# The chunked layer's weights and its first norm, prepared inside the FFN before it

## The chip, the cores and the metric

The kernel runs on one core of one Trainium2 chip. The metric is the device time of one execution of the whole program, in microseconds (us), as the median of several runs. Engines are called PE (matmul), DVE (vector), ACT (scalar, activations), POOL (GpSimd) and SP (the queue that issues the DMAs).

## The reference, cut to what matters

Two transformer-like layers work on x of shape 16 x 512 x 256 (16 batch elements). Layer 0 is softmax attention and an FFN, layer 1 is causal linear attention and a linear map. Each of the four starts with a layer norm, scaled and shifted per batch element, and ends with a gated residual.

```
h = _layernorm(x, axis=-1) * (1 + cb) + sb
x = x + gb * _L0_ffn_ref(h, ...)            # FFN, 256 -> 1024 -> 256
...
h = _layernorm(x, axis=-1) * (1 + ca) + sa
x = x + ga * _L1_attn_ref(h, L1_attn_w_attn, L1_attn_w_proj)
...
qkv = x @ w_attn                            # w_attn 256 x 768, w_proj 256 x 256
q = jax.nn.elu(to_tbhd(q)) + 1.0
k = jax.nn.elu(to_tbhd(k)) + 1.0
y = _linear_attention(q, k, v)
return y @ w_proj
```

## The kernel before

The program is four phases in a row: softmax attention (names `soft_`), FFN (`ffn_`, ahead of it `comp_`, which composes its weights), chunked linear attention (`lin_`), linear map (`out_`). Between two phases x goes through DRAM (`x_after`). Each phase holds its tiles in a `Memory`. When a `Memory` is left, all engines meet at a barrier, the semaphores are cleared, and they meet again. So no instruction of the chunked phase starts before the last store of the FFN has landed.

In a phase each engine has its own instruction stream, and `bodies` runs it over batch elements b = -1, 0, 1, then a hardware loop over pairs of elements, then the last ones up to b = 16. An engine's order is the order in which the code is written; semaphores tie the engines together. fp32 accuracy is kept by splitting each matmul operand into a high and a low part (`hi`, `lo`) of type fp32r, with three matmuls for each product.

**The FFN (L1494).** Body b holds eight steps j. In each, PE multiplies one up tile and one down tile, ACT applies the gelu (L1550), and DVE splits the result with a cast (L1572) and a subtraction (L1574). Beside that, body b prepares the norm of element b + 1: its statistics on DVE at j = 0, the power on POOL, the normalising on ACT at j = 2, and the split of h on DVE at j = 5. In body 15 there is no element 16 to prepare. Body 16 only finishes the last two down tiles and the residual: `gated` (DVE L130), `add` (POOL L137), store (SP L141).

**The start of the chunked phase (L743).** SP loads x of element 0 (`lin_ln_x`, L168) and the four weight matrices into `lin_stage` (L836). DVE computes the statistics of element 0 (L179 to L198, with the power on POOL, L194), splits the weights (L980, L984), then reduces `own` into `parity` (L987), for which it waits until POOL has made the constants `own` and `tri` (L863 to L872). Only then does its body -1 begin: statistics of element 1 (slots 6 to 12), then the split of h of element 0 (slots 12 and 13, L244 and L246). ACT normalises element 0 (L212) and modulates it (L225); PE transposes between the two (L218). PE's first product, q and k of element 0 (L1142), waits for the split of h and for five steps of the split weights:

```
if part == 0:
    e.wait_ge(norm.s["h_lo_done"], C * (bb + 1))
    if isinstance(bb, int) and bb == 0:
        e.wait_ge(s["w_split"], 5)
```

The `lin_ln_x` tile is one buffer. Its load for element b waits until element b - 1 has been normalised. POOL, in the before, first computes the power of element 0 and waits for it, and only then starts the constants.

Of the kernel before, what the change touches and what calls it, by code (L numbers as in the profile page):

```python
# [16 lines left out]
ALU = mybir.AluOpType  # L17
# [7 lines left out]
P = 128  # L25
D = 256
# [223 lines left out]
class Weights:  # L250


    def __init__(self, m, w_in):
        self.w_in = w_in
        self.parts = [m.sb(f"w_{part}", [P, 4, C, D], F32R) for part in ("hi", "lo")]
        self.s = {name: m.sem(name) for name in ("w_loaded", "w_hi_done", "w_split")}

    def load(self, e, stage):
        for i in range(4):
            e.dma_start(stage(i), self.w_in[i].rearrange("(c p) n -> p c n", p=P)).then_inc(self.s["w_loaded"], 16)  # L260

    def split(self, e, stage):
        hi, lo = self.parts
        e.wait_ge(self.s["w_loaded"], 64)
        for i in range(4):
            e.tensor_copy(hi[:, i], stage(i)).then_inc(self.s["w_hi_done"], 1)
            e.wait_ge(self.s["w_hi_done"], i + 1)
            e.tensor_tensor(lo[:, i], stage(i), hi[:, i].bitcast(F32), ALU.subtract).then_inc(self.s["w_split"], 1)


def softmax_phase(nc, m, n, x_in, x_out, weights, norm, gates, consts):
# [471 lines left out]

def chunked_phase(nc, m, n, x_in, x_out, w_in, gates, consts, mods):

    k = consts  # L750
    CHUNKS = 3
    wt = [m.sb(f"w_{part}", [P, 4, C, D], F32R) for part in ("hi", "lo")]
    stage = m.sb("stage", [P, 4, C, D])
    qT = m.sb("qT", [P, C, S])
    kT = m.sb("kT", [P, C, S])
    km = m.sb("km", [P, 2, C, S])
# [4 lines left out]
    own = m.sb("own", [P, CHUNKS, 2, 4, 32])  # L761
    parity = m.sb("parity", [P, 2])
    tri = m.sb("tri", [P, P])
    norm = Norm(m, x_in, k, *mods, copies=1)
    h = norm.h[0]
    oT = m.sb("oT", [P, 2, S])
    rec = m.sb("rec", [P, T * 4])
# [10 lines left out]
    pv = m.ps("pv")  # L778
    gen = [m.ps(f"gen{i}") for i in range(3)]

    names = """w_loaded w_hi_done w_split ones_set parity_set xres_loaded gate_loaded stored qk_ready v_ready kn_ready kv_ready st_ready
# [48 lines left out]
    with nc.Block() as block:  # L830

        @block.sync
        def _(e):
            norm.load(e, 0)
            for i in range(4):
                e.dma_start(stage[:, i], w_in[i].rearrange("(c p) n -> p c n", p=P)).then_inc(s["w_loaded"], 16)  # L836

            def store(b):
                e.wait_ge(s["x_done"], 2 * (b + 1))
                e.dma_start(x_out[b], xres[:]).then_inc(s["stored"], 16)  # L840

# [12 lines left out]
            bodies(e, n, body)  # L854
            store(n - 1)
            e.wait_ge(s["stored"], 16 * n)

        @block.gpsimd
        def _(e):
            norm.rsqrt(e, 0)  # L860
            e.wait_ge(norm.s["rstd_done"], 1)

            e.memset(own[:], 1.0).then_inc(s["ones_set"], 1)  # L863
            e.memset(tri[:], 1.0).then_inc(s["ones_set"], 1)
            e.wait_ge(s["ones_set"], 2)
# [37 lines left out]
        @block.scalar  # L903
        def _(e):
            def body(b, par, half_b):
                if isinstance(b, int) and b == -1:
                    for t in range(T):
                        norm.normalise(e, 0, t)
                for slot_ in range(SLOTS):
                    if slot_ in (20, 21, 22, 23) and valid(b + 2, n):  # L910
                        norm.normalise(e, b + 2, slot_ - 20)
# [52 lines left out]

        @block.vector
        def _(e):
            norm.all_statistics(e, 0)

            e.wait_ge(s["w_loaded"], 64)
            done = 0  # L970
            for i in range(4):
                src, parts = [stage[:, i]], [[wt[z][:, i]] for z in range(2)]
                if i == 2:

                    view = stage[:, i].rearrange("p k (c a e x) -> p (k c) a e x", c=C, a=4, e=2)
                    src = [view[:, :, :, ev, :] for ev in range(2)]
                    views = [wt[z][:, i].rearrange("p k (c e a x) -> p (k c) e a x", c=C, a=4, e=2) for z in range(2)]
                    parts = [[views[z][:, :, ev] for ev in range(2)] for z in range(2)]
                for x, hi in zip(src, parts[0]):
                    e.tensor_copy(hi, x).then_inc(s["w_hi_done"], 1)  # L980
                    done += 1
                e.wait_ge(s["w_hi_done"], done)
                for x, hi, lo in zip(src, *parts):
                    e.tensor_tensor(lo, x, hi.bitcast(F32), ALU.subtract).then_inc(s["w_split"], 1)  # L984
# [91 lines left out]
        def _(e):  # L1076
# [48 lines left out]
            def shared(what, part, bb, bank):  # L1125
# [7 lines left out]
                if what == "qk":  # L1133
                    which, c = part % 2, part // 2
                    if part == 0:
                        e.wait_ge(norm.s["h_lo_done"], C * (bb + 1))
                        if isinstance(bb, int) and bb == 0:
                            e.wait_ge(s["w_split"], 5)
                    first = True
                    for a, z in PASSES:  # L1140
                        for kc in range(C):
                            mm = e.matmul(bank[:], wt[a][:, which, kc, c * P:(c + 1) * P], h[z][:, kc, :],  # L1142
                                          start=first, stop=(a, z, kc) == (*PASSES[-1], C - 1))
                            first = False
                    mm.then_inc(s["qk_ready"], 1)
# [345 lines left out]
                        multiply(f, i * RING + r, r, False)  # L1491


def ffn_phase(nc, m, n, x_in, x_out, w_ab, picked, gates, consts, mods):  # L1494
# [6 lines left out]
    res = Stream(m, x_in, x_out, gates)  # L1501
    norm = Norm(m, res, consts, *mods, copies=2)
    RING = 4
    g32 = m.sb("g32", [P, 2, S])
    g = [m.sb(f"g_{part}", [P, RING, S], F32R) for part in ("hi", "lo")]
    up = [m.ps(f"up{i}") for i in range(2)]
# [5 lines left out]
    with nc.Block() as block:  # L1512

        @block.sync
        def _(e):
            res.load(e, 0, 0, 0)
            res.load_gates(e)

            def body(b, par, half_b):
                if valid(b + 2, n):  # L1520
                    res.load(e, b + 2, par, half_b + 1)
                if valid(b - 1, n):
                    res.store(e, b - 1)

            bodies(e, n, body)
            e.wait_ge(res.s["stored"], 16 * n)

        @block.gpsimd
        def _(e):
            def body(b, par, half_b):  # L1530
                if valid(b + 1, n):
                    norm.rsqrt(e, b + 1)
                if valid(b - 1, n):
                    res.add(e, b - 1, 0)
                    res.add(e, b - 1, 1)

            bodies(e, n, body)

        @block.scalar
        def _(e):  # L1540
            def body(b, par, half_b):
                for j in range(FT):
                    if j == 2 and valid(b + 1, n):
                        for t in range(T):
                            norm.normalise(e, b + 1, t)
                    if valid(b, n):
                        e.wait_ge(s["up_ready"], FT * b + j + 1)

                        since(e, s["g_lo_done"], FT * b + j - 1)
                        e.activation(g32[:, j % 2, :], up[j % 2][:], ACT.Gelu_apprx_tanh).then_inc(s["gelu_done"], 1)  # L1550
                    if j == 5 and valid(b + 1, n):
                        for c in range(C):
                            norm.modulate(e, b + 1, c, hT[c])

            bodies(e, n, body)

        @block.vector
        def _(e):
            def body(b, par, half_b):
                for j in range(FT):  # L1560
                    if j == 0 and valid(b + 1, n):
                        res.loaded(e, 1 - par, half_b + par)
                        norm.all_statistics(e, b + 1)
                    if j == 2 and valid(b - 1, n):
                        for part in range(2):
                            e.wait_ge(s["down_ready"], FT * b)
# [227 lines left out]
def program(nc, a, out):  # L1794
# [5 lines left out]
    with Memory(nc, "top") as top:  # L1800
# [10 lines left out]
        with Memory(nc, "soft") as m:  # L1811
# [4 lines left out]
        with Memory(nc, "ffn") as m:  # L1816
            ffn_phase(nc, m, n, mid[0], mid[1], ((a["a1"], a["b1"]), (a["a2"], a["b2"])), picked, gates[1], consts,
                      pair(0, 1))
        with Memory(nc, "lin") as m:
            chunked_phase(nc, m, n, mid[1], mid[2], a["w_attn1"], gates[2], consts, pair(1, 0))  # L1820
# [32 lines left out]
```

## Time and profile before

| what | value |
|---|---|
| median of 3 runs | 2161.93 us (2161.39 to 2167.58) |
| the profiled execution, its own time | 2175.35 us |
| its span in the trace | 2173.6 us |
| PE busy | 1905.8 us, 88% of the span |
| DVE, ACT, POOL busy | 66%, 49%, 23% |
| mean granted TensorE clock | 0.949 of full speed |

The span is the time from the first to the last instruction of the one execution that was profiled. That execution took 13.4 us longer than the median of the runs without a profile, so differences are worked out inside the trace and then taken off the median.

### The profile page before, as it was taken

To read this page: it belongs to the slowest core of one execution; us is meant where nothing else is said; L and a number is where in the kernel's file an instruction comes from. 1 tells how busy PE (TensorE), PEld (TensorE's weight loads), DVE (VectorE), ACT (ScalarE), POOL (GpSimd) and SP (SyncE) were. 2 spreads that over 40 slices of the span, in tenths; PEclk is the share of its full clock that TensorE was granted. 3 is DMA by queue.
4 is the path that set the end of the run, shared out by engine and by line. 5 is a ranking of instruction groups with operands and counts; after the bars stand their busy time and mean duration, and the time that the engine had idled before them with its cause. 6 is when DMAs were issued, how large, how long until landed. Compare 5 with 4: busy or idle time off the path is not lost. (4 is left out here: it accounts for less than half of the span.)

```text
span 2173.6 us, 50791 instructions
## 1 busy us (share of the span) xinstructions
PE 1905.8 (88%) x16538; PEld 1547.2 (71%) x16538; DVE 1440.7 (66%) x4213; ACT 1067.6 (49%) x2001; POOL 504.7 (23%) x723
## 2 busy tenths in 40 slices
PE   5799999998999999859799999968989988899466
PEld 4567667676766776548699999957877877787365
DVE  4578778787877887535466666645765756565487
ACT  1366566665666665524333333325545544554265
POOL 2322222222222222200011111121222222222133
PEclk9899999999999999979899999988999999999798
DMA  2444444443444444269411111111112121111233
GB/s 99 84 83 98 87 94 96 92 100 83 101 91 95 92 87 84 60 144 200 131 40 39 58 39 39 39 59 33 53 46 65 33 65 33 65 55 46 105 135 125
DMA packets 81179, 172.31 MB, mean 79 GB/s; under 512 B 19341, under 2 KB 31078, under 8 KB 80742
## 3 DMA queue, kind: packets, MB, share of 16 engines
q1 hardware_dynamic: 78950, 169.41, 30.4%
q8 instruction: 108, 1.77, 0.3%
q10 hardware_dynamic: 2048, 0.53, 0.1%
q14 instruction: 73, 0.60, 0.1%
HBM read 85.39 MB, written 33.62 MB: 55 GB/s over the span
## 5 line engine op out<-in xcount | busy, mean ns | idle before, releaser
L557 DVE CUSTOM_DVE_ANT_0 soft_nat<-soft_nat,soft_neg_mask 128x512 f32<-128x512 f32 (+3 forms) x1024 | 479.2, 515 | 146.9 <-PE soft_nat L632 134.8
L484 ACT ACTIVATE soft_pT<-soft_st 128x512 f32<-128x512 f32 x640 | 375.3, 598 | 322.5 <-PE soft_st L647 320.3
L462 POOL TENSOR_SCALAR_AFFINE_SELECT soft_pT<-soft_pT 128x256 f32<-128x256 f32 (+1 forms) x384 | 177.7, 485 | 619.2 <-ACT soft_pT L484 579.3
L647 PE MATMUL soft_st<-soft_pack 97*128 97x512 f32 (+3 forms) x1024 | 292.8, 348 | 25.8 <-DMA soft_pack<-soft_mrow 24.0
L632 PE MATMUL soft_nat<-soft_pack 96*128 96x512 f32 (+3 forms) x1024 | 282.0, 337 | 13.7 <-DVE soft_mcol L557 10.1
L632 PEld LDWEIGHTS soft_nat<-soft_pack 96*128 96x128 f32 x1024 | 176.0, 193 | 59.3 <-issue 28.6
L647 PEld LDWEIGHTS soft_st<-soft_pack 97*128 97x128 f32 x1024 | 167.6, 193 | 50.2 <-DMA soft_pack<-soft_mrow 44.0
L1550 ACT ACTIVATE ffn_g<-ffn_up 128x512 f32<-128x512 f32 x128 | 76.5, 598 | 222.6 <-PE ffn_up L1593 222.0
L661 PE MATMUL soft_pv<-soft_pT,soft_vaug 128*32 128x512 f32 (+3 forms) x2048 | 166.0, 442 | 1.5 <-ACT soft_oT L499 1.5
L893 POOL TENSOR_SCALAR_AFFINE_SELECT lin_pT<-lin_pT 128x512 f32<-128x512 f32 x128 | 78.8, 637 | 338.1 <-ACT lin_pT L918 338.1
L1006 DVE TENSOR_TENSOR lin_pT<-lin_st,lin_tri 128x512 f32<-128x512 f32 x128 | 82.3, 684 | 94.5 <-PE lin_st L1087 93.0
L557 DVE DVE_READ_ACCUMULATOR2_ANT soft_mcol<- 128x1 f32 x1024 | 143.8, 140 | 0.0
L1606 PE MATMUL ffn_down<-ffn_w_hi,ffn_g_hi 128*128 128x256 f32 x512 | 143.1, 280 | 0.0
L1606 PE MATMUL ffn_down<-ffn_w_lo,ffn_g_hi 128*128 128x256 f32 x512 | 142.9, 279 | 0.0
L1606 PE MATMUL ffn_down<-ffn_w_hi,ffn_g_lo 128*128 128x256 f32 x512 | 142.6, 278 | 0.0
L661 PEld LDWEIGHTS soft_pv<-soft_pT,soft_vaug 128*32 128x32 f32 x2048 | 54.0, 109 | 102.7 <-issue 98.7
L1572 DVE CAST ffn_g_hi<-ffn_g 128x512 fp32r<-128x512 f32 x128 | 58.9, 460 | 90.1 <-ACT ffn_g L1550 89.5
L1574 DVE TENSOR_TENSOR ffn_g_lo<-ffn_g,ffn_g_hi 128x512 fp32r<-128x512 f32 x128 | 103.2, 806 | 4.4
L1087 PE MATMUL lin_st<-lin_qT,lin_km 32*128 32x128 f32 x2048 | 82.7, 295 | 24.4 <-issue 24.4
L194 POOL TENSOR_TENSOR ffn_ln_rstd<-ffn_ln_veps,top_minus_half 128x4 f32<-128x4 f32 x16 | 16.3, 1017 | 376.3 <-DVE ffn_ln_veps L190 376.3
L1606 PEld LDWEIGHTS ffn_down<-ffn_w_hi,ffn_g_hi 128*128 128x128 f32 x512 | 96.3, 188 | 5.6
L1606 PEld LDWEIGHTS ffn_down<-ffn_w_lo,ffn_g_hi 128*128 128x128 f32 x512 | 96.1, 188 | 5.8
(235 smaller groups left out, 4369.0 us busy)
## 6 DMA issues: line engine op xcount, KB each, us to landing
soft_pack<-soft_split SPq DMA_DIRECT2D x768, 64.0 KB, 2.3
soft_ln_x<-in_x SPq DMA_DIRECT2D x16, 512.0 KB, 3.7
soft_xres<-in_x SPq DMA_DIRECT2D x16, 512.0 KB, 3.9
x_after<-soft_xres SPq DMA_DIRECT2D x16, 512.0 KB, 2.6
comp_raw<-in_b SPq DMA_DIRECT2D x32, 256.0 KB, 4.8
comp_raw<-in_a SPq DMA_DIRECT2D x32, 256.0 KB, 4.5
ffn_x<-x_after SPq DMA_DIRECT2D x16, 512.0 KB, 3.9
x_after<-ffn_x SPq DMA_DIRECT2D x16, 512.0 KB, 2.9
```

The lines of the kernel that those rows point to most:

```text
L462: e.affine_select(out=part, in_=part, pattern=[[0, part.shape[1]], [1, P]], compare_op=ALU.is_ge, fill=0.0, base=0, channel_multiplier=-1) ...
L484: e.activation(dst, bank[:], ACT.Exp, scale=float(HD) ** -0.5).then_inc(s[f"exp{i}_done"], 1)
L557: mm = e.tensor_tensor_reduce(bank[:, at:at + keys], bank[:, at:at + keys], neg_mask[:, S - keys:S], 1.0, LOWEST, ALU.add, ALU.max, cols[: ...
L632: mm = e.matmul(bank[:, at:at + keys], pack[0:MAX_ROW, 0, hd, P * t:P * t + P], pack[0:MAX_ROW, 1, hd, 0:keys], start=(i == 0), stop=True, ...
L647: mm = e.matmul(bank[:, at:at + S - P * t], pack[0:rows, 1, hd, P * t:P * t + P], pack[0:rows, 0, hd, P * t:S], start=True, stop=True, ski ...
L661: mm = e.matmul(pv[32 * hd:32 * hd + 32, P * j:S], vaug[par][:, j, 4 * G + hd, :], pT[G % 2][:, sl, at:at + S - P * j], start=(j == 0), st ...
L893: e.affine_select(out=rows, in_=rows, pattern=[[0, T], [1, P]], compare_op=ALU.is_ge, fill=0.0, base=0, channel_multiplier=-1).then_inc(s[ ...
L1006: e.tensor_tensor(pT[part % 2][:, i, :].rearrange("p (t x) -> p t x", t=T), st[i][:].rearrange("p (t x) -> p t x", t=T), tri[:].rearrange( ...
L1087: mm = e.matmul(st[a][:, cols], km[rows, ev, c, cols], qT[rows, c, cols], start=True, stop=True, tile_position=(32 * a, 0), skip_group_che ...
L1550: e.activation(g32[:, j % 2, :], up[j % 2][:], ACT.Gelu_apprx_tanh).then_inc(s["gelu_done"], 1)
L1574: e.tensor_tensor(g[1][:, j % RING, :], g32[:, j % 2, :], g[0][:, j % RING, :].bitcast(F32), ALU.subtract).then_inc(s["g_lo_done"], 1)
L1606: mm = e.matmul(bank[:, t % 2 * D:(t % 2 + 1) * D], g[z][:, j % RING, t * P:(t + 1) * P], w2[a][:, j, :], start=(i == 0 and j == 0 and t % ...
```

## The change

The weights' tiles and the norm's tiles of the chunked phase are now allocated in a `Memory` that encloses the FFN's. The staging tile belongs to the FFN. In the FFN's body 1, SP issues the four weight loads, waits until the first store has landed, and loads x of element 0 of the chunked phase. In body 15, DVE computes that element's statistics at j = 0 and splits one weight matrix at each of j = 3, 4, 5, 6; POOL computes the power; ACT normalises at j = 2. The chunked phase then starts with its constants and the transposes.

```
 class Weights:
+    def split_piece(self, e, stage, i):
+        src, parts = [stage(i)], [[self.parts[z][:, i]] for z in range(2)]
...
+        e.wait_ge(self.s["w_loaded"], 64)
+        for x, hi in zip(src, parts[0]):
+            e.tensor_copy(hi, x).then_inc(self.s["w_hi_done"], 1)
+        e.wait_ge(self.s["w_hi_done"], self.split_by[i])
+        for x, hi, lo in zip(src, *parts):
+            e.tensor_tensor(lo, x, hi.bitcast(F32), ALU.subtract).then_inc(self.s["w_split"], 1)
 chunked_phase:
         def _(e):                                  # sync
-            norm.load(e, 0)
-            for i in range(4):
-                e.dma_start(stage[:, i], w_in[i].rearrange("(c p) n -> p c n", p=P)).then_inc(s["w_loaded"], 16)
         def _(e):                                  # gpsimd
-            norm.rsqrt(e, 0)
-            e.wait_ge(norm.s["rstd_done"], 1)
         def body(b, par, half_b):                  # scalar
-                if isinstance(b, int) and b == -1:
-                    for t in range(T):
-                        norm.normalise(e, 0, t)
         def _(e):                                  # vector
-            norm.all_statistics(e, 0)
-            e.wait_ge(s["w_loaded"], 64)
-            for i in range(4):
...
 ffn_phase:
+    stage = m.sb("stage", [P, 4, C, D])
             def body(b, par, half_b):              # sync
+                if isinstance(b, int) and b == 1:
+                    next_weights.load(e, lambda i: stage[:, i])
+                    e.wait_ge(res.s["stored"], 16)
+                    next_norm.load(e, 0)
             def body(b, par, half_b):              # gpsimd
+                if isinstance(b, int) and b == n - 1:
+                    next_norm.rsqrt(e, 0)
             for j in range(FT):                    # scalar
+                    if j == 2 and isinstance(b, int) and b == n - 1:
+                        for t in range(T):
+                            next_norm.normalise(e, 0, t)
             for j in range(FT):                    # vector
+                    if j == 0 and isinstance(b, int) and b == n - 1:
+                        next_norm.all_statistics(e, 0)
+                    if j in (3, 4, 5, 6) and isinstance(b, int) and b == n - 1:
+                        next_weights.split_piece(e, lambda i: stage[:, i], j - 3)
```

The line numbers of the changed kernel differ from those above. On DVE, the start of the chunked phase stands in the kernel before as follows (the two branches are the jump into the new phase):

```order
L965 UNCONDITIONAL_BRANCH
L179 BN_STATS lin_ln_stats<-lin_ln_x 128x6 x4
L188 BN_AGGR lin_ln_mv<-lin_ln_stats 128x2 x4
L190 TENSOR_SCALAR lin_ln_veps<-lin_ln_mv 128x4
L198 SCALAR_TENSOR_TENSOR lin_ln_nmr<-lin_ln_mv,lin_ln_rstd 128x4
L980 CAST lin_w_hi<-lin_stage 128x512
L984 TENSOR_TENSOR lin_w_lo<-lin_stage,lin_w_hi 128x512
```

and, after the rest of the split weights, goes on with `parity`. Of the changed kernel the same place, from the FFN's last instructions on:

```order
L130 TENSOR_TENSOR ffn_gated<-ffn_down,ffn_gate 128x512 x2
L1496 UNCONDITIONAL_BRANCH
L967 UNCONDITIONAL_BRANCH
L970 TENSOR_REDUCE lin_parity<-lin_own 128x2
L179 BN_STATS lin_ln_stats<-lin_ln_x 128x6 x4
L244 CAST lin_ln_h_hi<-lin_ln_h 128x512
L246 TENSOR_TENSOR lin_ln_h_lo<-lin_ln_h,lin_ln_h_hi 128x512
```

All that stood ahead of `parity` has left the phase; the statistics that still stand behind it are those of element 1. On POOL, before, from the FFN's last instructions to the constants (L66 clears the semaphores):

```order
L137 TENSOR_TENSOR ffn_x<-ffn_x,ffn_gated 128x512 x6
L1512 UNCONDITIONAL_BRANCH
L66 ISA
L858 UNCONDITIONAL_BRANCH
L194 TENSOR_TENSOR lin_ln_rstd<-lin_ln_veps,top_minus_half 128x4
L863 MEMSET lin_own 128x768
L864 MEMSET lin_tri 128x128
L866 AFFINE_SELECT lin_tri<-lin_tri 128x128
L872 AFFINE_SELECT lin_own<-lin_own 128x256 x6
```

and of the changed kernel:

```order
L137 TENSOR_TENSOR ffn_x<-ffn_x,ffn_gated 128x512 x2
L194 TENSOR_TENSOR lin_ln_rstd<-lin_ln_veps,top_minus_half 128x4
L137 TENSOR_TENSOR ffn_x<-ffn_x,ffn_gated 128x512 x4
L1496 UNCONDITIONAL_BRANCH
L66 ISA
L866 UNCONDITIONAL_BRANCH
L868 MEMSET lin_own 128x768
L869 MEMSET lin_tri 128x128
L871 AFFINE_SELECT lin_tri<-lin_tri 128x128
L877 AFFINE_SELECT lin_own<-lin_own 128x256 x6
```

The power of element 0 has moved between the adds of the FFN, and the constants come first in the chunked phase. In the FFN's body 15, DVE now holds, at j = 3, 4 and 5 (one cast and one subtraction of g, then a weight matrix):

```order
L1567 CAST ffn_g_hi<-ffn_g 128x512
L1569 TENSOR_TENSOR ffn_g_lo<-ffn_g,ffn_g_hi 128x512
L275 CAST lin_w_hi<-ffn_stage 128x512
L278 TENSOR_TENSOR lin_w_lo<-ffn_stage,lin_w_hi 128x512
L1567 CAST ffn_g_hi<-ffn_g 128x512
L1569 TENSOR_TENSOR ffn_g_lo<-ffn_g,ffn_g_hi 128x512
L275 CAST lin_w_hi<-ffn_stage 128x512
L278 TENSOR_TENSOR lin_w_lo<-ffn_stage,lin_w_hi 128x512
L1567 CAST ffn_g_hi<-ffn_g 128x512
L1569 TENSOR_TENSOR ffn_g_lo<-ffn_g,ffn_g_hi 128x512
L275 CAST lin_w_hi<-ffn_stage 128x4x64 x2
L278 TENSOR_TENSOR lin_w_lo<-ffn_stage,lin_w_hi 128x4x64 x2
```

There the before has the pairs of g alone.

## Rows read from the trace of the kernel before

**Rows 1.** Windows: stretch, its us, each engine's busy us, granted clock, DMA share, GB/s

```profile
1410.00:1430.00 20.00, 20.00 (x134) 18.19 (x133) 11.01 (x20) 5.64 (x9) 2.02 (x2) 1.00 0.00 1
...
1446.40:1450.00 3.60, 0.08 (x1) 0.00 (x0) 1.29 (x2) 0.00 (x0) 2.48 (x2) 1.00 0.00 0
...
1470.40:1473.90 3.50, 3.50 (x8) 2.79 (x9) 0.55 (x6) 0.55 (x1) 1.01 (x1) 0.50 0.00 0
...
1480.00:1488.00 8.00, 7.22 (x73) 5.90 (x72) 2.25 (x3) 1.68 (x3) 1.23 (x2) 0.57 0.16 62
```

**Rows 2.** PE in order of time: start, us, engine, line, what, count, idle before

```profile
1444.92 0.28 PE L1606 MATMUL ffn_down<-ffn_w_hi,ffn_g_hi 128*128 128x256 f32 x1
...
1446.20 0.27 PE L1606 MATMUL ffn_down<-ffn_w_hi,ffn_g_lo 128*128 128x256 f32 x1
1462.66 1.97 PE L218 MATMUL lin_gen<-top_ident,lin_ln_n 128*128 128x128 f32 x8 [16.18 <-ACT lin_ln_n L212]
1470.38 1.22 PE L1142 MATMUL lin_gen<-lin_ln_h_hi,lin_w_hi 128*128 128x512 f32 x2 [5.76 <-DVE lin_ln_h_lo L246]
```

**Rows 3.** SP in order of time, the last store and the first load

```profile
1449.80 0.34 SPq L141 DMA_DIRECT2D x_after<-ffn_x  x1
1453.74 0.34 SPq L168 DMA_DIRECT2D lin_ln_x<-x_after  x1
```

**Rows 4.** DVE in order of time at the start of the chunked phase

```profile
1457.07 1.40 DVE L179 BATCH_NORM_STATS2 lin_ln_stats<-lin_ln_x 128x6 f32<-128x256 f32 x4 [9.27 <-DMA lin_ln_x<-x_after]
...
1460.42 0.96 DVE L980 CAST lin_w_hi<-lin_stage 128x512 fp32r<-128x512 f32 x1
...
1465.78 0.79 DVE L984 TENSOR_TENSOR lin_w_lo<-lin_stage,lin_w_hi 128x512 fp32r<-128x512 f32 x1
1466.50 0.41 DVE L987 TENSOR_REDUCE lin_parity<-lin_own 128x2 f32<-128x256 f32 x1
1466.83 1.39 DVE L179 BATCH_NORM_STATS2 lin_ln_stats<-lin_ln_x 128x6 f32<-128x256 f32 x4
...
1469.64 0.69 DVE L246 TENSOR_TENSOR lin_ln_h_lo<-lin_ln_h,lin_ln_h_hi 128x512 fp32r<-128x512 f32 x1
```

**Rows 5.** POOL in order of time, the constants

```profile
1460.36 0.74 POOL L863 MEMSET lin_own<- 128x768 f32 x1
1461.04 0.48 POOL L864 MEMSET lin_tri<- 128x128 f32 x1
1461.60 0.66 POOL L866 TENSOR_SCALAR_AFFINE_SELECT lin_tri<-lin_tri 128x128 f32<-128x128 f32 x1
1462.33 3.72 POOL L872 TENSOR_SCALAR_AFFINE_SELECT lin_own<-lin_own 128x256 f32<-128x256 f32 x6
```

**Rows 6.** The line of the six selects: duration ns min/median/max, first and last start

```profile
L872 POOL TENSOR_SCALAR_AFFINE_SELECT lin_own<-lin_own x6: 499/515/765, 1462.3 to 1465.5; 128x256 f32<-128x256 f32 x6
```

**Rows 7.** A select of the softmax phase, in order of time

```profile
65.59 0.29 POOL L436 TENSOR_SCALAR_AFFINE_SELECT soft_neg_mask<-soft_neg_mask 128x128 f32<-128x128 f32 x1
```

**Rows 8.** SP and POOL in order of time at the start of the last phase

```profile
2032.07 0.35 SPq L118 DMA_DIRECT2D out_x<-x_after  x1
...
2032.08 0.53 POOL L1676 MEMSET out_bias_rows<- 128x512 f32 x1 [4.10 <-POOLq L67]
2032.54 0.20 POOL L1677 MEMSET out_pick<- 128x128 f32 x1
```

**Rows 9.** ACT in order of time, the two modulations and the table load

```profile
1463.81 1.63 ACT L225 ACTIVATE lin_ln_h<-lin_gen,top_mods 128x512 f32<-128x512 f32 x2 [1.20 <-PE lin_gen L218]
1465.46 1.28 ACT L930 ACT_TABLE_LOAD   x1
```

**Rows 10.** DVE in order of time in the FFN's body 15

```profile
1429.59 1.67 DVE L1574 TENSOR_TENSOR ffn_g_lo<-ffn_g,ffn_g_hi 128x512 fp32r<-128x512 f32 x1
...
1442.94 0.43 DVE L1572 CAST ffn_g_hi<-ffn_g 128x512 fp32r<-128x512 f32 x1 [1.65 <-ACT ffn_g L1550]
1443.41 0.69 DVE L1574 TENSOR_TENSOR ffn_g_lo<-ffn_g,ffn_g_hi 128x512 fp32r<-128x512 f32 x1
```

**Rows 11.** Waits of 1600 to 1975 us: who for whom, total, times, longest

```profile
PE lin_st L1087 <- issue: 24.4, 10, 2.9
```

More of the change, by code:

```diff
@@ L250, with __init__ @@
 class Weights:
-    def __init__(self, m, w_in):
-        self.w_in = w_in
+    def __init__(self, m, w_in, by_parity=()):
+        self.w_in, self.by_parity = w_in, by_parity
         self.parts = [m.sb(f"w_{part}", [P, 4, C, D], F32R) for part in ("hi", "lo")]
         self.s = {name: m.sem(name) for name in ("w_loaded", "w_hi_done", "w_split")}
+        self.split_by = []
+        for i in range(4):
+            self.split_by.append((self.split_by[-1] if i else 0) + (2 if i in by_parity else 1))
     def load(self, e, stage):
@@ L260, in load @@
             e.dma_start(stage(i), self.w_in[i].rearrange("(c p) n -> p c n", p=P)).then_inc(self.s["w_loaded"], 16)
+    def split_piece(self, e, stage, i):
+        src, parts = [stage(i)], [[self.parts[z][:, i]] for z in range(2)]
+        if i in self.by_parity:
+            view = stage(i).rearrange("p k (c a e x) -> p (k c) a e x", c=C, a=4, e=2)
+            src = [view[:, :, :, ev, :] for ev in range(2)]
+            views = [self.parts[z][:, i].rearrange("p k (c e a x) -> p (k c) e a x", c=C, a=4, e=2) for z in range(2)]
+            parts = [[views[z][:, :, ev] for ev in range(2)] for z in range(2)]
+        e.wait_ge(self.s["w_loaded"], 64)
[4 more added lines that the diff above has]
+            e.tensor_tensor(lo, x, hi.bitcast(F32), ALU.subtract).then_inc(self.s["w_split"], 1)
     def split(self, e, stage):
-        hi, lo = self.parts
-        e.wait_ge(self.s["w_loaded"], 64)
         for i in range(4):
-            e.tensor_copy(hi[:, i], stage(i)).then_inc(self.s["w_hi_done"], 1)
-            e.wait_ge(self.s["w_hi_done"], i + 1)
-            e.tensor_tensor(lo[:, i], stage(i), hi[:, i].bitcast(F32), ALU.subtract).then_inc(self.s["w_split"], 1)
+            self.split_piece(e, stage, i)
 def softmax_phase(nc, m, n, x_in, x_out, weights, norm, gates, consts):
@@ L742, in _, with chunked_phase @@
             bodies(e, n, body)
-def chunked_phase(nc, m, n, x_in, x_out, w_in, gates, consts, mods):
+def chunked_phase(nc, m, n, x_in, x_out, weights, norm, gates, consts):
     k = consts
     CHUNKS = 3
-    wt = [m.sb(f"w_{part}", [P, 4, C, D], F32R) for part in ("hi", "lo")]
-    stage = m.sb("stage", [P, 4, C, D])
+    wt = weights.parts
     qT = m.sb("qT", [P, C, S])
@@ L763, in chunked_phase @@
     tri = m.sb("tri", [P, P])
-    norm = Norm(m, x_in, k, *mods, copies=1)
     h = norm.h[0]
@@ L779, in chunked_phase @@
     gen = [m.ps(f"gen{i}") for i in range(3)]
-    names = """w_loaded w_hi_done w_split ones_set parity_set xres_loaded gate_loaded stored qk_ready v_ready kn_ready kv_ready st_ready
+    names = """ones_set parity_set xres_loaded gate_loaded stored qk_ready v_ready kn_ready kv_ready st_ready
         pv_ready nrm_ready aT_ready o_ready ex_done low_done feat_done km_done kn_done v_done sums_done copied_dve copied_act
@@ L966, in _ @@
         def _(e):
-            norm.all_statistics(e, 0)
-            e.wait_ge(s["w_loaded"], 64)
-            done = 0
-            for i in range(4):
[L972 to L984, printed above, removed]
             e.wait_ge(s["ones_set"], 9)
@@ L1137, in shared @@
                         if isinstance(bb, int) and bb == 0:
-                            e.wait_ge(s["w_split"], 5)
+                            e.wait_ge(weights.s["w_split"], 5)
                     first = True
@@ L1491, in _, with ffn_phase @@
                         multiply(f, i * RING + r, r, False)
-def ffn_phase(nc, m, n, x_in, x_out, w_ab, picked, gates, consts, mods):
+def ffn_phase(nc, m, n, x_in, x_out, w_ab, picked, gates, consts, mods, next_weights, next_norm):
     w1 = [m.sb(f"w1_{part}", [P, C, F], F32R) for part in ("hi", "lo")]
@@ L1815, in program @@
             softmax_phase(nc, m, n, a["x"], mid[0], weights, norm, gates[0], consts)
-        with Memory(nc, "ffn") as m:
-            ffn_phase(nc, m, n, mid[0], mid[1], ((a["a1"], a["b1"]), (a["a2"], a["b2"])), picked, gates[1], consts,
-                      pair(0, 1))
         with Memory(nc, "lin") as m:
-            chunked_phase(nc, m, n, mid[1], mid[2], a["w_attn1"], gates[2], consts, pair(1, 0))
+            weights, norm = Weights(m, a["w_attn1"], by_parity=(2,)), Norm(m, mid[1], consts, *pair(1, 0), copies=1)
+            with Memory(nc, "ffn") as own:
+                ffn_phase(nc, own, n, mid[0], mid[1], ((a["a1"], a["b1"]), (a["a2"], a["b2"])), picked, gates[1], consts,
+                          pair(0, 1), weights, norm)
+            chunked_phase(nc, m, n, mid[1], mid[2], weights, norm, gates[2], consts)
         with Memory(nc, "out") as m:
```

## The prediction

> **What bounds the kernel now.** I read the windows over the border between the FFN and the chunked phase first. In the FFN, PE is busy 20.00 of 20.00 us at full clock, so nothing there can be late without PE showing it, and nothing that other engines do there costs time while PE stays full. Then from 1446.4 us it stops [rows 1]. The PE rows say for how long: its last down matmul starts at 1446.20, the eight transposes of the chunked phase come at 1462.66, and the first product of q and k at 1470.38 [rows 2]. Between 1446.5 and 1470.4 PE does 2 us of work. This gap of 23.9 us is what the change can act on. Its first part it cannot touch: the last residual, the store, issued at 1449.80, its landing and the barriers, until SP issues the first load of the new phase at 1453.74 [rows 3]. I call 1453.74 the start.
>
> The DVE rows show what fills the rest. The load lands and the statistics of element 0 start at 1457.07; the split of the weights runs from 1460.42 to 1466.57 (1465.78 + 0.79); then `parity` at 1466.50, the statistics of element 1 at 1466.83, and two casts and subtractions of h, the last ending at 1470.33 (1469.64 + 0.69), 0.05 before PE starts [rows 2, 4]. So the chain that ends last is: load, statistics, split of weights, `parity`, statistics of element 1, split of h. From `parity`'s start to PE's first product it is 1470.38 - 1466.50 = 3.88 us, and that piece stays as it is.
>
> **What the change does, term by term.**
>
> *Removed from the chain:* the wait for the load (1453.74 to 1457.07), the statistics and the power of element 0 (to 1460.42) and the split of the weights (6.15 us). If nothing else held `parity`, DVE could start it at once. It waits for something else, though: POOL's constants. Before, these took from 1460.36 to 1466.05 (1462.33 + 3.72), and were done 0.45 us ahead of `parity` [rows 4, 5]. They were hidden behind the split of the weights with almost nothing to spare. That cover is gone, and they are what is late next.
>
> *When can POOL begin?* Before, it computed the power of element 0 first. Now the first memset is its first instruction. At the start of the last phase, where POOL also has a memset first, that starts at 2032.08, 0.01 after SP's first DMA at 2032.07 [rows 8]. So 1453.75.
>
> *How long do the constants take?* As they ran before: 1466.05 - 1460.36 = 5.69 us. That is the upper bound. But they ran beside the split of the weights, and now DVE has nothing to do there. Rows of the same operations without such company: a 128x128 memset takes 0.20 us against 0.48 here (0.28 less), a 128x128 select 0.29 against 0.66 (0.37 less) [rows 5, 7, 8]. Of the six selects the longest took 0.765 and the median 0.515 [rows 6]; six at 0.515 with the present gap of 0.07 are 3.44 us instead of 3.72 (0.28 less). Together 0.93 less: 4.76 us, done at 1458.51. I take the lower value, because two of its three parts are rows of the same operation at the same size. The DVE rows show the other side of it: a subtraction of g in the FFN that takes 0.69 us takes 1.67 in the step where POOL adds [rows 10].
>
> The Trainium skill ("SBUF — State Buffer", "Who interferes with whom") says that a DVE instruction with two SBUF inputs contends with a GpSimd instruction that reads SBUF, and not with one that only writes. By that rule the selects speed up, as their rows say; a memset would be slowed by the casts alone. By the rule the sum is the 4.76 us, without it the 5.69.
>
> *Added in its place:* DVE starts `parity` about 0.04 after POOL: 1458.55 (1459.48 with the upper bound). Then the unchanged 3.88 us: the first product at 1462.43 (1463.36). Against 1470.38 that is 7.95 us earlier (7.0). I take 7.9.
>
> *Is anything later than DVE in that piece?* The statistics of element 1 need its load, now SP's first instruction in the phase. Landing as late after issue as before, 1457.07 - 1453.74 = 3.33 us, it is there at 1457.07 and DVE asks for it at about 1458.9: covered by 1.8 us. The split of h needs the transposes and the modulations. From the first transpose to the end of the second modulation it is 1465.44 - 1462.66 = 2.78 us [rows 2, 9]; starting at 1453.8 that ends at 1456.6, and DVE asks at about 1460.3: covered by 3.7 us. ACT's table load of 1.28 us still falls before its first exponential.
>
> *Moved into the FFN:* statistics, power and normalising of element 0 stand in body 15 where every other body has those of its next element, and PE is full in those bodies too. The split of the weights is new work: one matrix at each of j = 3 to 6. A cast of 0.43 and a subtraction of 0.69 need 1.12 us, and DVE sits idle 1.65 us before each cast of g in this body [rows 10]. The third matrix is split in four instructions and may take up to 1.9 us; it overruns by 0.25 us, and the next step gives that back. PE needs the last split of g, which ended at 1444.10 (1443.41 + 0.69), for its last down tile at 1444.92 [rows 2, 10]: another 0.8 us to spare. Cost 0. If that cover failed wholly, the 6.15 us of the split would come back as time.
>
> *Moved on SP:* five DMAs and one wait for a store in body 1. Queued behind them is the load of element 4, which DVE wants two bodies later. The store lands some 3 us after its issue (1449.80 to below 1453.74 at the end of the phase). Cost 0.
>
> *The clock.* PE's clock was at 0.50 when it began its first products, and full after 1473.9; a second low stretch followed inside 1480 to 1488 [rows 1]. Before, an idle stretch, 2 us of transposes and again 5.8 us of idle time stood ahead of the products; now 7.3 us, the same transposes, and 6.6 us. I take the same climb after the first product. What a whole further low stretch costs I estimate from the window of 1480 to 1488: a mean of 0.57 over 8 us is 6.9 us at half clock, so at most 3.4 us of matmul time lost.
>
> **The sum.** 7.9 us off the gap. In the profiled execution 2175.35 - 7.9 = 2167.4; its span runs from 2173.6 to 2165.7. That execution is 13.4 us above the median of the runs, for reasons that the change doesn't touch, so the forecast is 2161.93 - 7.9 = **2154.0**.
>
> **The rivals.**
>
> 1. *A late start of POOL or DVE.* The engines jump into new code, and POOL's first instructions, which used to wait for DVE anyway, are on the chain now. At the back edge of the chunked loop PE stands idle with nothing to wait for, 24.4 us in 10 stalls, the longest 2.9 [rows 11]. The same before POOL's first memset takes 2.9 of the 7.9: 5.0 us, 2156.9. The start of the last phase speaks against it (0.01 us). The Trainium skill ("Runtime: NRT & Kernel Launch", "Instruction fetch mechanics") says that a taken branch to a page that isn't held stalls until it is fetched; by that a stall is possible at each such jump. Chance 0.14.
> 2. *The load of element 1 is the gate, POOL isn't.* Then DVE begins the statistics of element 1 at 1457.07, and from there it is 1470.38 - 1466.83 = 3.55 us to the product [rows 2, 4]: 1460.6, 9.8 us earlier, 2152.1. POOL would have to make the constants in under 3.3 us, while the six selects alone need 3.3. Chance 0.04.
> 3. *The split of the weights lengthens the FFN.* If the 6.15 us came back, 1.8 us of gain were left: 2160.2. The 1.65 us of idle time in each step speak against it. Chance 0.05.
> 4. *Slower.* The stalls at the chunked loop's back edge grow, because code ahead of it moved. There are five back edges with two stalls each; one more stall of 2.9 us at each is 14.5 us, less 7.9 is 6.6 slower: 2168.5. It decides from 1.6 us for each edge on. Against it: PE's instructions are the same in number and order, and those on DVE only change places ahead of the loop. Chance 0.05.
> 5. *One low stretch of the clock more than before* in most runs: 7.9 - 3.4 = 4.5 us, 2157.4. Chance 0.06; one less would give 2150.6.
>
> The forecast holds 0.66. Its own range is 2152.5 to 2155.5 (7.0 us from the upper bound of the constants, and a us for the clock). For 8 times in 10 I add rivals 1 and 5 on one side and 2 on the other: 2151.0 to 2158.5. About 0.3%, 6.5 us, is what a measurement of this kernel tells from no change. Faster: the forecast nearly whole, and rival 2, 0.67. Same: rivals 1, 3 and 5 and a rest of the forecast, 0.27. Slower: rival 4 and what I have not seen, 0.06.
>
> **What would show it.** In the profile after, PE should stand between its last down matmul and the first product of q and k for about 16.0 us instead of 23.9, with eight transposes at once after the start. DVE should wait in `parity` for POOL's last select; the selects should take near 0.5 us each, the memset of `tri` 0.20. `lin_w_hi` and `lin_w_lo` should lie in body 15 with PE still full. I would be wrong if POOL's first memset starts later than SP's first DMA, if the load and not POOL releases DVE, or if PE has gaps in body 15.

## The result and the profile after

Over 22 runs of each, the changed kernel took 2161.95 us (median), the kernel before 2167.81. The two medians differ by 5.9 us. The ratio, which leaves out one run of the changed kernel in a slower state (2182.76 us), is 0.9968, with a 95% interval of 0.9955 to 0.9981: 6.9 us faster, between 4.1 and 9.8. A second series, 12 runs of the changed kernel, gave 0.9970 (0.9952 to 0.9988). The forecast ratio was 2154.0 / 2161.93 = 0.9963, inside both intervals. The forecast time was 7.95 us too low, and 3.45 us outside its range. Of the 7.95 us, 5.9 are the kernel before: its median over 22 runs lies that much above the one of the three runs shown first. The other 2.0 are the difference between the 7.9 us forecast and the 5.9 us between the medians.

The profiled execution of the changed kernel had a span of 2161.2 us. Its windows, with the columns of [rows 1], over the FFN's body 15 and after the first product of the chunked phase:

```profile
1420.00:1440.00 20.00, 20.00 (x138) 18.36 (x137) 14.46 (x26) 5.55 (x11) 2.74 (x2) 1.00 0.07 27
1456.00:1460.80 4.80, 4.76 (x11) 3.81 (x12) 1.72 (x8) 0.60 (x1) 1.02 (x1) 0.50 0.00 0
1461.00:1481.00 20.00, 15.55 (x239) 12.88 (x238) 10.15 (x21) 12.13 (x22) 2.46 (x4) 1.00 0.08 28
```

PE is as full in the FFN as before, with the split of the weights now beside it. The FFN isn't longer either: from its first load to PE's last down matmul it is 387.5 us here (386.9 in a second trace, e8), and 387.7 in the kernel before (386.3 in e1). The clock after the first product stayed at half for 4.8 us or more, where it was 3.5 in [rows 1]; the second low stretch of [rows 1] is missing here. A second trace of the kernel before, taken later (e1 below), looks like the changed kernel in both points, so the change isn't what made the difference:

```profile
1461.10:1466.00 4.90, 4.87 (x12) 3.82 (x13) 1.72 (x8) 0.60 (x1) 1.01 (x1) 0.50 0.00 0
1466.00:1486.00 20.00, 15.58 (x235) 12.97 (x236) 9.88 (x20) 12.13 (x22) 2.46 (x4) 0.99 0.09 28
```

PE in order of time (start, us, engine, line, what, count, idle before), to be held against [rows 2]:

```profile
1440.10 0.28 PE L1603 MATMUL ffn_down<-ffn_w_hi,ffn_g_lo 128*128 128x256 f32 x1
1447.60 1.94 PE L218 MATMUL lin_gen<-top_ident,lin_ln_n 128*128 128x128 f32 x8 [7.22 <-PEq L67]
1456.04 1.22 PE L1125 MATMUL lin_gen<-lin_ln_h_hi,lin_w_hi 128*128 128x512 f32 x2 [6.50 <-DVE lin_ln_h_lo L246]
```

From the start of the last down matmul to the first product it is 15.94 us; in [rows 2] it was 24.18. The gap lost 8.2 us. SP's first load shows the start of the phase ([rows 3] has the same two):

```profile
1443.69 0.34 SPq L141 DMA_DIRECT2D x_after<-ffn_x  x1
1447.55 17.93 SPq L168 DMA_DIRECT2D lin_ln_x<-x_after  x2
```

POOL in order of time, against [rows 5]:

```profile
1447.56 0.74 POOL L868 MEMSET lin_own<- 128x768 f32 x1 [3.89 <-POOLq L67]
1448.23 0.20 POOL L869 MEMSET lin_tri<- 128x128 f32 x1
1448.51 0.29 POOL L871 TENSOR_SCALAR_AFFINE_SELECT lin_tri<-lin_tri 128x128 f32<-128x128 f32 x1
1448.87 3.03 POOL L877 TENSOR_SCALAR_AFFINE_SELECT lin_own<-lin_own 128x256 f32<-128x256 f32 x6
1451.96 1.96 POOL L882 MEMSET lin_vaug<- 128x1024 f32 x2
```

It starts 0.01 us after SP and is done with the constants 4.34 us later, where the same instructions took 5.69. DVE, against [rows 4], waits for exactly that (the bracket names the releaser), and then runs the piece that the forecast kept:

```profile
1451.93 0.42 DVE L970 TENSOR_REDUCE lin_parity<-lin_own 128x2 f32<-128x256 f32 x1 [10.23 <-POOL lin_own L877]
1452.27 1.39 DVE L179 BATCH_NORM_STATS2 lin_ln_stats<-lin_ln_x 128x6 f32<-128x256 f32 x4
1453.58 0.61 DVE L244 CAST lin_ln_h_hi<-lin_ln_h 128x512 fp32r<-128x512 f32 x1
1454.23 0.69 DVE L246 TENSOR_TENSOR lin_ln_h_lo<-lin_ln_h,lin_ln_h_hi 128x512 fp32r<-128x512 f32 x1
1454.84 0.42 DVE L244 CAST lin_ln_h_hi<-lin_ln_h 128x512 fp32r<-128x512 f32 x1
1455.29 0.69 DVE L246 TENSOR_TENSOR lin_ln_h_lo<-lin_ln_h,lin_ln_h_hi 128x512 fp32r<-128x512 f32 x1
```

In body 15 the third weight matrix, the longest of the four, lies between two steps of g like this:

```profile
1431.70 0.69 DVE L1569 TENSOR_TENSOR ffn_g_lo<-ffn_g,ffn_g_hi 128x512 fp32r<-128x512 f32 x1
1432.31 0.49 DVE L275 CAST lin_w_hi<-ffn_stage 128x256 fp32r<-128x256 f32 x2
1432.83 0.76 DVE L278 TENSOR_TENSOR lin_w_lo<-ffn_stage,lin_w_hi 128x256 fp32r<-128x256 f32 x2
1434.04 0.43 DVE L1567 CAST ffn_g_hi<-ffn_g 128x512 fp32r<-128x512 f32 x1 [0.45 <-ACT ffn_g L1543]
```

0.45 us of idle time is left even there, and the next step still waits for ACT.

### The profile page after: what moved, and what is told of

Same layout as the page of the kernel before. It is cut to its first block and busy times, and to the rows that moved or that the text cites. A ratio compares the mean times of both kernels' runs of the same rounds, so it can differ in the third digit from the quotient of the medians.

```text
span 2161.2 us, 50791 instructions
## 1 busy us (share of the span) xinstructions
PE 1901.3 (88%) x16538; PEld 1542.8 (71%) x16538; DVE 1439.4 (67%) x4213; ACT 1066.0 (49%) x2001; POOL 502.1 (23%) x723
## 5 line engine op out<-in xcount | busy, mean ns | idle before, releaser
L661 PE MATMUL soft_st<-soft_pack 97*128 97x512 f32 (+3 forms) x1024 | 291.4, 347 | 23.9 <-DMA soft_pack<-soft_mrow 22.1
L646 PEld LDWEIGHTS soft_nat<-soft_pack 96*128 96x128 f32 x1024 | 175.5, 193 | 58.2 <-issue 26.8
L1070 PE MATMUL lin_st<-lin_qT,lin_km 32*128 32x128 f32 x2048 | 82.2, 293 | 25.5 <-issue 25.5
```

Source lines behind the costliest of these rows:

```text
L646: mm = e.matmul(bank[:, at:at + keys], pack[0:MAX_ROW, 0, hd, P * t:P * t + P], pack[0:MAX_ROW, 1, hd, 0:keys], start=(i == 0), stop=True, ...
L661: mm = e.matmul(bank[:, at:at + S - P * t], pack[0:rows, 1, hd, P * t:P * t + P], pack[0:rows, 0, hd, P * t:S], start=True, stop=True, ski ...
L1070: mm = e.matmul(st[a][:, cols], km[rows, ev, c, cols], qT[rows, c, cols], start=True, stop=True, tile_position=(32 * a, 0), skip_group_che ...
```

## The experiments

Two theories stood. *The gate theory*, that of the prediction: from the start of the chunked phase PE waits for DVE, DVE for POOL's constants, and those were slowed by the split of the weights. *The size theory*: PE was held by the DVE work itself, so what counts is how many us of it are moved. And one step, the level of 2161.93 us from which the gain was taken, was in doubt by itself.

What is read from each trace are three starts: PE's last down matmul, SP's first load of the chunked phase, and PE's first product of q and k. The table gives the time from SP's first load to the first product, and, for what lies outside the change, when the FFN's first load is issued and the time from the first product to SP's first load of the last phase.

| kernel | first load to first product | FFN's first load at | first product to last phase |
|---|---|---|---|
| before | 16.64 | 1058.5 | 561.7 |
| changed | 8.49 | 1052.6 | 562.6 |
| e1, before again | 16.64 | 1050.7 | 566.5 |
| e2, norm alone moved | 10.22 | 1051.5 | 562.9 |
| e3, weights alone moved | 15.77 | 1050.7 | 564.2 |
| e4, constants 4 us later | 12.54 | 1051.4 | 565.5 |
| e5, split of h first | 4.85 | 1048.4 | 563.0 |
| e6, also constants in the FFN | 4.25 | 1050.1 | 563.1 |
| e7, only constants in the FFN | 7.01 | 1048.9 | 565.7 |
| e8, changed again | 8.50 | 1055.1 | 562.5 |

**e1, the kernel before against itself.** No edit.

> This is the kernel before, unchanged, timed against itself. It measures how far a median of this kernel moves by itself. The step in doubt is the one that took the 2161.93 us of three runs as the level from which 7.9 us are subtracted. If that level was a low draw (theory), the ratio here is 1.000, single times spread over 10 us and more, and medians lie nearer 2168 than 2162. If the level is firm and the change really gained less than its gap (rival), single times stay within 3 us of 2162.

The ratio was 0.9997 (0.9977 to 1.0018), with 12 runs from 2164.25 to 2178.19 us, median 2171.69. The kernel before, in the same rounds and those of later runs, had medians of 2170.30 (17 runs) and 2169.75 (27 runs). So 2161.93 was a low draw, and the rival, times within 3 us of 2162, falls. The table shows where at least part of the spread comes from: all ten traces run the same code up to the FFN, and its first load comes between 1048.4 and 1058.5 us. The chunked phase after the first product varies by 4.8 us more. In both kernels the first product followed SP's first load at the same distance within 0.01 us.

**e2, the norm alone moved.** The staging tile lies in the outer `Memory` here, so that the chunked phase can read it.

```
 ffn_phase, vector:
-                    if j in (3, 4, 5, 6) and isinstance(b, int) and b == n - 1:
-                        next_weights.split_piece(e, lambda i: stage[:, i], j - 3)
 chunked_phase, vector:
+            weights.split(e, lambda i: stage[:, i])
             e.wait_ge(s["ones_set"], 9)
```

> Loads and norm of element 0 stay in the FFN; the split of the weights is back at the start of the chunked phase, ahead of parity. Read is the time from SP's first load of the phase to PE's first product of q and k: 16.64 us before, 8.49 after. Theory (DVE's order and POOL's constants set it): the split takes its 6.1 us from the start, POOL's constants run beside it and take 5.7 us as before, both end together, then 3.9 to 4.1 us: 10.1 to 10.3 us. Rival (the constants were short after the change for another reason than DVE's idle time): the selects keep their 0.5 us and the memset of tri 0.20. Rival on the size (all of the split comes back): 8.49 + 6.1 = 14.6 us.

It was 10.22 us. DVE and POOL at the start of the phase, in order of time:

```profile
1445.22 1.12 DVE L275 CAST lin_w_hi<-lin_stage 128x512 fp32r<-128x512 f32 x1 [5.89 <-PEq L67]
...
1450.89 0.69 DVE L278 TENSOR_TENSOR lin_w_lo<-lin_stage,lin_w_hi 128x512 fp32r<-128x512 f32 x1
1451.50 0.41 DVE L971 TENSOR_REDUCE lin_parity<-lin_own 128x2 f32<-128x256 f32 x1
```

```profile
1445.18 0.74 POOL L868 MEMSET lin_own<- 128x768 f32 x1 [3.89 <-POOLq L67]
1445.86 0.21 POOL L869 MEMSET lin_tri<- 128x128 f32 x1
1446.14 0.35 POOL L871 TENSOR_SCALAR_AFFINE_SELECT lin_tri<-lin_tri 128x128 f32<-128x128 f32 x1
1446.56 4.02 POOL L877 TENSOR_SCALAR_AFFINE_SELECT lin_own<-lin_own 128x256 f32<-128x256 f32 x6
1450.64 2.12 POOL L882 MEMSET lin_vaug<- 128x1024 f32 x2
```

The split takes 6.4 us and is the gate; the constants are done 0.9 us before `parity`. The six selects take 4.02 us beside it, and 3.03 us alone. Moving the split of the weights, 4.7 us of DVE work in the changed kernel's body 15 or 6.4 here, is worth 10.22 - 8.49 = 1.73 us. The size theory falls. The rival on the constants named two signs, and they part: the selects are slow again, which speaks against it, but the memset of `tri` was 0.21, not 0.48, although a cast ran beside it. Here it was the cast that gave way, 1.12 us instead of 0.42; in [rows 4, 5] the cast took 0.96 and the memset 0.48. So the constants took 5.40 us in all, not the 5.7 expected, and ended ahead of the split, not with it.

**e3, the weights alone moved.**

```
 chunked_phase:
+            norm.load(e, 0)                          # sync, first
+            norm.rsqrt(e, 0)                         # gpsimd, ahead of the constants
+            e.wait_ge(norm.s["rstd_done"], 1)
+            norm.all_statistics(e, 0)                # vector, ahead of parity
```

and the matching lines taken out of the FFN, with the four `normalise` back at the head of ACT's body -1.

> Only loads and split of the weights are in the FFN; load, statistics, power and normalising of element 0 are back at the start of the chunked phase. Theory: the constants start behind the power again, 6.6 us after the start, take 4.4 us with an idle DVE beside them, then 4.0 us: 15.0 us from the first load to the first product, so this half of the change brings 1.6 us alone. Rival (the split of the weights was what held PE, and moving it brings its whole 6.1 us): 10.5 us.

15.77 us, 0.8 more than the theory said, and far from 10.5. DVE in order of time shows the 0.8:

```profile
1451.06 0.16 DVE L198 SCALAR_TENSOR_TENSOR lin_ln_nmr<-lin_ln_mv,lin_ln_rstd 128x4 f32<-128x4 f32 x1 [1.13 <-POOL lin_ln_rstd L194]
1455.47 0.42 DVE L979 TENSOR_REDUCE lin_parity<-lin_own 128x2 f32<-128x256 f32 x1 [4.25 <-POOL lin_own L882]
1456.85 1.41 DVE L179 BATCH_NORM_STATS2 lin_ln_stats<-lin_ln_x 128x6 f32<-128x256 f32 x4 [0.96 <-DMA lin_ln_x<-x_after]
```

With the norm in the phase, the load of element 1 waits for the one `lin_ln_x` buffer: SP issues it at 1453.36, once ACT has normalised element 0, and it lets DVE go on 3.49 us later. It is the next gate, 0.96 us after `parity`. So of the 8.15 us that the trace gained before the first product (16.64 - 8.49), the split alone brings 0.87, load and norm alone 6.42; the last 0.86 come only with both.

**e4, the constants made later.**

```
+            for i in range(4):
+                e.memset(vaug[i % 2]..., 1.0).then_inc(s["spare"], 1)
+                e.wait_ge(s["spare"], i + 1)
             e.memset(own[:], 1.0).then_inc(s["ones_set"], 1)
```

> The changed kernel, with four more memsets on POOL ahead of the constants (each 0.95 us and 0.05 of gap, 4.0 us). Theory (POOL's constants are what DVE and so PE wait for): the first product comes 4.0 us later, 12.5 us after the first load. Rival (the load of element 1, landing about 3.3 us after its issue, or another wait is the gate): it stays near 8.5 us.

12.54 us, 4.05 more than 8.49. POOL is the gate, us for us:

```profile
1453.97 0.42 DVE L973 TENSOR_REDUCE lin_parity<-lin_own 128x2 f32<-128x256 f32 x1 [14.29 <-POOL lin_own L880]
```

**e7, the constants made in the FFN.** `own` and `tri` lie in the outer `Memory`, and POOL makes them in the FFN's body 1 after its adds (for room, half of the staging shares a tile with the norm):

```
 ffn_phase, gpsimd:
+                if isinstance(b, int) and b == 1:
+                    make_masks(e, *masks)
```

> The changed kernel, the constants made in the FFN's body 1, DVE's order as in the changed kernel. Theory: the load of element 1 is late next. It lands 2.9 to 3.3 us after its issue, then 3.6 us from the statistics to the product: 6.5 to 6.9 us from the first load to the first product. Rival (POOL was not the gate): 8.5 us.

7.01 us: POOL has left the chain, and rival 2 of the prediction, the load of element 1, has become the gate, as DVE's rows say:

```profile
1443.59 0.42 DVE L958 TENSOR_REDUCE lin_parity<-lin_own 128x2 f32<-128x256 f32 x1 [5.94 <-PEq L67]
1446.99 1.41 DVE L179 BATCH_NORM_STATS2 lin_ln_stats<-lin_ln_x 128x6 f32<-128x256 f32 x4 [2.98 <-DMA lin_ln_x<-x_after]
```

SP issued that load at 1443.55, so the statistics start 3.44 us after it (the expectation had 2.9 to 3.3), and 3.57 us later comes the product.

**e5, the split of h first.** Only DVE's order in body -1 changes. Nothing that PE's first product needs stands behind a wait for POOL or for the load any more:

```
-            e.wait_ge(s["ones_set"], 9)
-            e.tensor_reduce(parity[:], ...)
             def body(b, par, half_b):
+                first = isinstance(b, int) and b == -1
-                        if slot_ in STATISTICS:
+                        if slot_ in STATISTICS and not first:
                             norm.statistics(e, b + 2, STATISTICS.index(slot_))
+                        if slot_ == 14 and first:
+                            e.wait_ge(s["ones_set"], 9)
+                            e.tensor_reduce(parity[:], ...)
+                            for t in range(T):
+                                norm.statistics(e, b + 2, t)
```

> The changed kernel, with DVE's order at the start of the chunked phase turned: first the split of h of element 0, then parity and the statistics of element 1. Nothing is left out. Theory: DVE waits for the modulation alone (its second half is there 2.8 us after the start), so the first product comes 4.1 us after the first load if the splits are not slowed, and 5.2 us if the selects beside them slow them; against 8.49. In time 3.3 to 4.4 us below the changed kernel, 10 to 12.5 us below the kernel before, a ratio of 0.9943 to 0.9954. Rival (the time saved in the gap is given back, as parity and the statistics of element 1 are late for what follows): the first product is early, but the ratio stays at that of the changed kernel, 0.9968.

4.85 us, between the two ends. The ratio to the kernel before is 0.9955 (0.9934 to 0.9976), median 2156.49 us: just outside the 0.9943 to 0.9954 expected, and the interval holds the rival's 0.9968 too. It also overlaps that of the changed kernel, 0.9955 to 0.9981. Set directly against the changed kernel's runs in the same rounds (e8, median 2161.24), e5 is 4.75 us lower, and its run is the faster one in 94 of the 120 pairs of one run of each. That speaks for e5 without proving it: reshuffling the 22 times between the two gives so uneven a share in about 1 case of 40. The trace has 3.64 us less before the first product, and the chunked phase after it is as long as in the changed kernel within 0.5 us (563.0 against 562.6 and 562.5), so nothing is seen to be given back. DVE in order of time:

```profile
1445.45 0.59 DVE L244 CAST lin_ln_h_hi<-lin_ln_h 128x512 fp32r<-128x512 f32 x1 [7.83 <-ACT lin_ln_h L225]
1446.07 0.79 DVE L246 TENSOR_TENSOR lin_ln_h_lo<-lin_ln_h,lin_ln_h_hi 128x512 fp32r<-128x512 f32 x1
1446.79 0.66 DVE L244 CAST lin_ln_h_hi<-lin_ln_h 128x512 fp32r<-128x512 f32 x1
1447.48 0.79 DVE L246 TENSOR_TENSOR lin_ln_h_lo<-lin_ln_h,lin_ln_h_hi 128x512 fp32r<-128x512 f32 x1
1448.62 0.42 DVE L977 TENSOR_REDUCE lin_parity<-lin_own 128x2 f32<-128x256 f32 x1 [0.34 <-POOL lin_own L877]
```

and the selects beside it, the line's durations (ns, min/median/max):

```profile
L877 POOL TENSOR_SCALAR_AFFINE_SELECT lin_own<-lin_own x6: 447/508/767, 1444.8 to 1447.8; 128x256 f32<-128x256 f32 x6
```

**e6, both.** The edits of e5 and e7 together.

> As the turned order, and the constants own and tri are made by POOL in the FFN's body 1 (half of the staging then lies in a tile of the norm, for room). Theory: no select runs beside the splits, the first product comes 4.1 us after the first load, and in time it equals the turned order or is up to 1 us faster. Rival (the splits are not slowed by POOL): 4.1 us in both.

4.25 us, 0.6 less than e5, and 0.15 more than expected. The same four instructions of DVE, with no select beside them:

```profile
1446.58 0.43 DVE L244 CAST lin_ln_h_hi<-lin_ln_h 128x512 fp32r<-128x512 f32 x1 [7.88 <-ACT lin_ln_h L225]
1447.04 0.69 DVE L246 TENSOR_TENSOR lin_ln_h_lo<-lin_ln_h,lin_ln_h_hi 128x512 fp32r<-128x512 f32 x1
1447.65 0.42 DVE L244 CAST lin_ln_h_hi<-lin_ln_h 128x512 fp32r<-128x512 f32 x1
1448.10 0.69 DVE L246 TENSOR_TENSOR lin_ln_h_lo<-lin_ln_h,lin_ln_h_hi 128x512 fp32r<-128x512 f32 x1
```

First cast to the end of the last subtraction: 2.21 us here, 2.82 in e5. The rival, 4.1 us in both, falls. The ratio is 0.9938 (0.9910 to 0.9965), median 2153.82 us, the lowest of all. Whether it is faster than e5 the times can't tell.

**e8, the changed kernel again.** No edit.

> The changed kernel once more, timed in the same rounds. Theory: its gain is the 8.2 us that the gap lost in the traces, so the ratio is 0.9962; with medians that wander by several us in five rounds it may read 0.994 to 0.999. In the trace the time from the first load to the first product is 8.5 us again, within 0.2. Rival (part of the gap's gain is given back in the chunked phase, whose length grew from 561.7 to 562.6 us between the two traces): the chunked phase is longer than 562 us again, and the ratio lies at 0.998.

8.50 us and a ratio of 0.9970. The chunked phase was 562.5 us, against 561.7 and 566.5 in the two traces of the kernel before. The phase is longer than 562 us again, as the rival said, and the interval (0.9952 to 0.9988) holds the rival's 0.998 as well as the theory's 0.9962. But the 0.9 us by which the first two traces differed are less than the 4.8 us by which the kernel before differs from itself, so they are no sign that time is given back. That a part of 1 or 2 us is given back, the times can't exclude.

## Why the prediction was right or wrong

- *What bounds it, and the chain.* Right. The gap went from 23.9 to 15.7 us, and its first part, from the last matmul to SP's first load, stayed (7.27 and 7.17 us).
- *The cover is gone, POOL's constants are late next.* Right. DVE's row names POOL as releaser, and e4 moves the product by what it adds to POOL.
- *When POOL can begin.* Right, 0.01 us after SP. Rival 1, a late start, did not occur in any of the seven traces in which POOL begins with a memset.
- *How long the constants take.* The right direction, the size a little off: 4.34 us, not 4.76. The memset and the select of `tri` came as their rows said (0.20, 0.29). The six selects took 0.447 us each; the median and even the least of [rows 6], 0.515 and 0.499, were still slowed. So the company of DVE was the right cause: e2 slowed the selects again (4.02 us for the six), and e5 slowed the splits and the selects together. The rule that the prediction took from the Trainium skill ("SBUF — State Buffer", "Who interferes with whom"), on DVE instructions with two SBUF inputs, agrees with the subtractions: 0.79 us instead of 0.69 in e5 beside selects, which read, and 0.69 in e2 at 1450.89 beside the memset of `vaug` (from 1450.64), which only writes. What the prediction added, that a memset would be slowed by the casts, the kernel before shows for `tri` (0.48) and e2 does not (0.21, the cast gave way).
- *The unchanged 3.88 us.* 4.11. The first cast of h takes 0.61 instead of 0.42, beside POOL's memset of `vaug`, which now meets it. In e4 that memset meets it too and it takes 0.62; in e7 the memset is over and it takes 0.41. The two misses, 0.42 less and 0.23 more, leave 8.2 us of gain in the gap, where 7.9 were forecast. That the sum came so close is in part luck: they point opposite ways.
- *The work moved into the FFN costs nothing.* Right: PE 20.00 of 20.00 us in body 15, and the FFN as long as before. The 1.65 us of idle time before "each cast of g" was read too widely: of the eight casts of body 15 in the kernel before, those of j = 2 and 3 have 0.45 and 0.49. The four before which the weights were put, those of j = 4 to 7, do have 1.65. The estimate for the third matrix was too high (1.25 us of instructions, not 1.9).
- *The clock.* Not the same climb: 4.8 us or more at half clock after the first product instead of 3.5, and a later low stretch missing. The kernel before differs from itself in the same way (e1: 4.9 us or more, and 0.99 over the next 20 us), so one trace was too little to take the climb from. Over the runs this is within what the times can't resolve. Rival 4, longer stalls at the back edge, didn't come either: 25.5 us in 10 stalls against 24.4 in [rows 11], and 26.8 in e1, with unchanged code.
- *The level.* This step failed: "the forecast is 2161.93 - 7.9 = 2154.0". The change gained 6.9 us in the timed runs, and the 7.9 us forecast lie inside that interval, but they were taken off a median of three runs that lay at the low end (22 runs: 2161.34 to 2175.75, median 2167.81). The range had no term for this at all: it was made of the constants, the clock and rivals 1, 2 and 5, 7.5 us in all, while single runs of the kernel spread over 14.4 us. The profile had given a sign, as the profiled execution was 13.4 us longer. The prediction put that down to reasons outside the change and then trusted the three runs. A profile doesn't cost that much: those of the changed kernel, e1, e5, e6 and e8 lie within 2.5 us of the medians of their kernels, on either side. The 2175.35 us lie at the top of the 22 runs, and two of the three runs at their bottom. With 2167.81 as the level, the same subtraction gives 2159.9, 2.0 below what was measured, and the range, moved with it, would have held the 2161.95.

What stays open: why the time ahead of the FFN moves by 10 us between executions of the same code, and whether the difference between 8.2 us in the traces and 6.9 in the times is more than noise (the interval holds both).

## What to carry to other kernels

When work is taken off the head of a phase, look for what was hidden behind it with little to spare: here constants that ended 0.45 us before they were needed took over as the gate, and of the 16.6 us head only 8.2 went, while turning the order of a few DVE instructions took another 3.6. Put first in an in-order stream what the bottleneck engine waits for, and behind it everything that itself has to wait. And give an absolute time only with the spread of the baseline: the difference worked out from the trace was 0.3 us from that of the traces and 1.0 from that of the times, the level it was taken from was off by 5.9.

## What the runs showed of the hardware

- POOL's select of 128x256 takes 0.447 us with DVE idle, 0.498 to 0.826 us in e2, beside DVE's casts and subtractions on SBUF tiles. In the other direction, DVE's cast of 128x512 takes 0.41 to 0.43 us alone, 0.59 and 0.66 beside selects (e5), 0.61 beside a memset, and 1.12 as the first one of e2, beside the memsets of `own` and `tri`. The selects of e2:

```profile
L877 POOL TENSOR_SCALAR_AFFINE_SELECT lin_own<-lin_own x6: 498/544/826, 1446.6 to 1450.1; 128x256 f32<-128x256 f32 x6
```

- After the jump into the chunked phase the first instructions on PE, POOL and, where it had nothing to wait for (e2, e7), DVE started within 0.05 us of SP's first DMA, without a stall, while the back edge of the chunked loop shows stalls of up to 4.4 us (e1).
- After an idle stretch PE's first products ran at a granted clock of 0.50, for 3.5 us in [rows 1] and for 5.3 us or more in e5, and the length differed between two executions of the same kernel (3.5 us before, 4.9 or more in e1). In e5:

```profile
1448.30:1453.60 5.30, 5.27 (x12) 4.13 (x13) 3.47 (x13) 0.60 (x1) 3.20 (x4) 0.50 0.00 0
```
